# Feed-forward rounds: the row statistics of one group in four move from DVE's batch-norm instruction to second outputs of ACT's activations

## The chip, the cores and the metric

One core of one Trainium2 chip runs the whole program in one launch. The metric is the device time of that core in microseconds; the median of three runs is quoted. A profile of one further execution shows what each engine did.

## The reference, cut to what matters

The network has four stages over `x` of 4096 rows by 128 columns: graph attention, a feed-forward stage of 30 rounds, a second graph attention, and a mixture of experts. The change is in the second stage alone, which is given a layer-normed `x` and computes, 30 times:

```python
def step(h, _):
    h = h + 0.01 * jnp.tanh(h)
    h = h * jax.nn.sigmoid(h)              # silu
    mu  = jnp.mean(h, axis=-1, keepdims=True)
    var = jnp.mean(jnp.square(h - mu), axis=-1, keepdims=True)
    h = (h - mu) * jax.lax.rsqrt(var + 1e-5) * ln_w + ln_b
    h = jnp.einsum('bsc,dc->bsd', h, W) + b
    return (h, None)
```

## The kernel before

The 4096 rows are 32 blocks of 128 (the partitions). Four blocks make a group, so a round has eight groups (g = 0 to 7). Two groups make a step (p = 0 to 3, `NP` is 4), and four groups make a half (q = 0, 1; `HB` is 16 blocks). Everything stays in on-chip memory: `hN` holds h, scaled by 100 (`UP`), `tN` (2 slots) the tanh, `sN` (4 slots) the silu, `sT` the transposed silu. The centring by the mean is folded into the weights `wz`, so that a round needs of its rows only the variance.

Each engine runs its own loop of steps, in a fixed order of issue, and semaphores tie the loops together. For group g of round it:

- ACT makes the tanh (`tanh`, L571) from `hN`. POOL adds it to `hN` in place (`sum_`, L614). ACT makes the silu into `sN` (`silu`, L580). PE transposes it (`turn`, L541), ACT copies the result out of PSUM (`take_turned`, L587), and PE multiplies with `wz` (`product`, L549). One instruction of ACT or POOL covers a group, 128x512; PE works by blocks.
- DVE measures the silu by blocks with `bn_stats` (`measure`, L680), which gives counts, means and squared deviations of the even and of the odd columns. `short` joins these for the 16 blocks of a half and takes the inverse root of the variance with two Newton steps: 13 small dependent instructions (`ROOT`, L694 to L715). At last DVE writes the next h of each block from the product, that root and a constant (`affine`, L655); in the last round `result` (L671) does so into `X`.

ACT's order in step p is tanh(2p), tanh(2p+1), then the two copies of the step before, then silu(2p), silu(2p+1). DVE's order in step p is the eight `affine` of step p, then the eight `measure` of step p-1. In steps 1 and 3 the 13 instructions of `short` are laid between these one by one, the one of half 1 of the round before in step 1 and the one of half 0 of this round in step 3: the first eight stand before the `affine`, the other five before the first five `measure`. PE's order in a step is the transposes of step p-1 and then the products of step p-2.

Waits that matter here: `silu` waits for POOL's sum (`g_ready`) and for the `measure` of the group that had its slot of `sN` four groups earlier (`stats`); `tanh` waits for the `affine` of its group (`h_ready`); `measure` waits for the silu (`s_ready`).

Of the kernel before, what the change touches and what calls it, by code (L numbers as in the profile page):

```python
# [16 lines left out]
ALU = mybir.AluOpType  # L17
ACT = mybir.ActivationFunctionType
AX_X = mybir.AxisListType.X
F32 = mybir.dt.float32  # L20
# [8 lines left out]
D = 128  # L29
NB = N // P  # L30
GB = 4
NG = NB // GB
# [4 lines left out]
EPS = 1e-5  # L37
# [8 lines left out]
RSQRT_K = 0.703952253  # L46
RSQRT_C = 2.38924456
# [21 lines left out]
def rsqrt_start(v, y):  # L69

    return dict(out=y.bitcast(I32), in0=v.bitcast(I32), scalar1=-0.5, scalar2=RSQRT_MAGIC,
                op0=ALU.mult, op1=ALU.add)


def back(it, g, lag, per=NG):

    return (it, g - lag) if g >= lag else (it - 1, g - lag + per)


def wait_use(eng, sem, it, g, slots, base=0, per=NG):  # L80


    if isinstance(it, int) and it == 0 and g < slots:
        return
    eng.wait_ge(sem, it * per + (base + g + 1 - slots))
# [24 lines left out]
def network(nc, x, adj_t, wq, wk, wv, a0, ln_w, ln_b, wf, bf, a1, gate_w, gate_b, w1, w2, w3, out):  # L110
    with ExitStack() as ctx:
        def sb(name, shape, dt):
            return ctx.enter_context(nc.sbuf_tensor(name, shape, dt))
# [8 lines left out]
        work = sb("work", [P, WORK], U8)  # L122
        ps = ctx.enter_context(nc.psum_tensor("ps", [P, 8, 512], F32))

        def view(region, at, shape, dt, size):
            n = 1
            for s in shape:
                n *= s
            names = "abcd"[:len(shape)]
            flat = region[:, at:at + n * size].bitcast(dt)  # L130
            if len(shape) == 1:
                return flat
            return flat.rearrange(f"p ({' '.join(names)}) -> p {' '.join(names)}",
                                  **{names[i]: shape[i] for i in range(len(shape) - 1)})
# [32 lines left out]
        with ExitStack() as c1:  # L167
            def sem1(name):
                return c1.enter_context(nc.semaphore(name))
# [25 lines left out]
            stats = sem1("row_stats")  # L195
# [284 lines left out]
        UP = 100.0  # L480
        NP = NG // 2
        PB = 2 * GB
        NH = 2
        HB = NB // NH
        hN = view(work, 0, [NB, D], F32, 4)
        tN = view(work, 16384, [2, GB, D], F32, 4)
        sN, sT = (view(work, 20480 + i * 8192, [4, GB, D], F32, 4) for i in range(2))
# [9 lines left out]
        with ExitStack() as c2:  # L497
            def sem2(name):
                return c2.enter_context(nc.semaphore(name))
# [6 lines left out]
            s_ready = sem2("s_ready")  # L506
            stats = sem2("stats")
# [2 lines left out]
            z_psum = sem2("z_psum")  # L510
            root_chain = sem2("root_chain")
            xc = sem2("xc")
            ROOT = 13
            zero_ok = sem2("zero_ok")
            zero_out = sem2("zero_out")
            fst = ps[:, 6, 0:NH * HB * 6].rearrange("p (q b k) -> p q b k", q=NH, k=6)
            fps = ps[:, 7, 0:NH * 4 * HB].rearrange("p (q k b) -> p q k b", q=NH, k=4)
            fsec = view(work, 36864, [NH, HB, 2], F32, 4)
            fs = view(work, 38400, [NH, 7, HB], F32, 4)
# [3 lines left out]
            def rows(g):  # L523
                return slice(g * GB, (g + 1) * GB)
# [40 lines left out]
            @block.scalar  # L565
            def _(act):
                def tanh(it, g):
                    act.wait_ge(h_ready, it * NG + g + 1)

                    wait_use(act, g_ready, it, g, 2)  # L570
                    act.activation(tN[:, g % 2, :, :], hN[:, rows(g), :], ACT.Tanh, scale=1.0 / UP).then_inc(  # L571
                        t_ready, 1)

                def silu(it, g):
                    act.wait_ge(g_ready, it * NG + g + 1)

                    wait_use(act, sT_psum, it, g, 4)
                    if not (isinstance(it, int) and it == 0 and g < 4):
                        act.wait_ge(stats, it * NB + (g - 3) * GB)
                    act.activation(sN[:, g % 4, :, :], hN[:, rows(g), :], ACT.Silu, scale=1.0 / UP).then_inc(  # L580
                        s_ready, 1)

                def take_turned(it, g):
                    act.wait_ge(sT_psum, it * NG + g + 1)

                    wait_use(act, z_psum, it, g, 4)
                    act.activation(sT[:, g % 4, :, :], ps[:, 4 + g % 2, :].rearrange("p (b i) -> p b i", b=GB),  # L587
                                   ACT.Copy).then_inc(sT_ready, 1)

                def step(it, p, first=False, last=False):  # L590
                    for k in range(2):
                        if not last:
                            tanh(it, 2 * p + k)
                    for k in range(2):
                        if not (first and p < 1):
                            it1, p1 = back(it, p, 1, NP)
                            take_turned(it1, 2 * p1 + k)
                    for k in range(2):
                        if not last:
                            silu(it, 2 * p + k)  # L600

                run(act, step, ITERS, per=NP, lag=1)

# [24 lines left out]
            def _(dve):  # L628
                ch = Chain(dve, dchain)
                dve.tensor_scalar(c100, c_nat[:, :], UP, None, ALU.mult).then_inc(c_up, 1)  # L630
                for b in range(NB):
                    ch.add(dve.bn_aggr(mv[:, b, :], st6[:, b, :]))
                ch.done()
# [11 lines left out]
                def affine(it, p, c):  # L645
# [3 lines left out]
                    if c == 0:  # L649
                        dve.wait_ge(root_chain, it1 * (NH * ROOT) + (p // 2 + 1) * ROOT)  # L650
                    if b == 0:
# [8 lines left out]
                def result(p, c):  # L660
# [3 lines left out]
                    if cc == 0:  # L664
                        dve.wait_ge(root_chain, (ITERS - 1) * (NH * ROOT) + (p // 2 + 1) * ROOT)
                        ch.link(dve.tensor_scalar(fs[:, p // 2, 6, :], fs[:, p // 2, 5, :], 1.0 / UP, None, ALU.mult))
# [8 lines left out]

                def measure(it, p, c):
                    g, b = 2 * p + c // GB, c % GB
                    if b == 0:
                        dve.wait_ge(s_ready, it * NG + g + 1)
                    dve.bn_stats(fst[:, p // 2, (p % 2) * PB + c, :], sN[:, g % 4, b, :]).then_inc(stats, 1)  # L680

                def short(i, it, q):

                    d, m2, y = fs[:, q, 0, :], fs[:, q, 2, :], fs[:, q, 5, :]
                    d_ps, v_ps, w_ps, u_ps = (fps[:, q, k, :] for k in range(4))
                    st, sec = fst[:, q, :, :], fsec[:, q, :, :]
                    if i == 0:
                        dve.wait_ge(stats, it * NB + (q + 1) * HB)
                    else:

                        dve.wait_ge(root_chain, it * (NH * ROOT) + (q * ROOT + i))

                    if i == 0:
                        ins = dve.tensor_copy(sec, st[:, :, 4:6])  # L694
                    if i == 1:
                        ins = dve.tensor_tensor(d, st[:, :, 1], sec[:, :, 0], ALU.subtract)
                    if i == 2:
                        ins = dve.tensor_tensor(d_ps, st[:, :, 1], sec[:, :, 0], ALU.subtract)
                    if i == 3:
                        ins = dve.scalar_tensor_tensor(m2, st[:, :, 2], D * EPS, sec[:, :, 1], ALU.add, ALU.add)  # L700
                    if i == 4:
                        ins = dve.tensor_tensor(w_ps, d_ps, d, ALU.mult)
                    if i == 5:
                        ins = dve.scalar_tensor_tensor(v_ps, w_ps, D / 4, m2, ALU.mult, ALU.add)

                    if i == 6:
                        ins = dve.tensor_scalar(**rsqrt_start(v_ps, y))
                    up = UP * D ** 0.5
                    k, c = (RSQRT_K, RSQRT_K * RSQRT_C) if i < 10 else (0.5 * up, 1.5 * up)
                    if i in (7, 10):  # L710
                        ins = dve.tensor_tensor(w_ps, v_ps, y, ALU.mult)
                    if i in (8, 11):
                        ins = dve.scalar_tensor_tensor(u_ps, w_ps, -k, y, ALU.mult, ALU.mult)
                    if i in (9, 12):
                        ins = dve.scalar_tensor_tensor(y, u_ps, c, y, ALU.add, ALU.mult)  # L715
                    ins.then_inc(root_chain, 1)

                def step(it, p, first=False, last=False):
# [4 lines left out]
                    for i in range(2 * PB):  # L723
                        if i < ROOT and p == 1 and not first:
                            short(i, it - 1, 1)
                        if i < ROOT and p == 3 and not last:
                            short(i, it, 0)
# [561 lines left out]
        with ExitStack() as c4:  # L1289
            def sem4(name):  # L1290
                return c4.enter_context(nc.semaphore(name))
# [11 lines left out]
            stats = sem4("row_stats4")  # L1303
# [619 lines left out]
```

## Time and profile before

| | |
|---|---|
| median of three runs | 1257.72 us (1257.0 to 1257.82) |
| the profiled execution's own time | 1256.92 us |
| its span, first to last instruction | 1255.2 us |
| mean granted TensorE clock | 0.955 of full |
| the 30 rounds in the span | about 254 to 781 us |
| busy in the span | DVE 1035.7, PE 1003.3, ACT 797.8, POOL 470.3 us |

The span leaves out 1.7 us of the profiled execution's own time. A busy time is the union of an engine's instructions; two that follow each other overlap in the record, so the mean length of an instruction is more than it adds to a row of them. What it adds is read from the distance between starts.

### The profile page before, as it was taken

What the parts mean: (1) busy time and instruction counts of PE and PEld (TensorE: products, weight loads), DVE (VectorE), ACT (ScalarE), POOL (GpSimd) and SP (SyncE); (2) the same over time, 40 slices, a digit from 0 to 9 for tenths busy, and PEclk for the clock granted to TensorE, in tenths of its full rate; (3) what the DMA queues carried; (4) which work ended last, traced back from release to release, by engine and by line L of the source; (5) the groups of instructions that cost most, each with busy time, mean ns of one, the idle gap of its engine ahead of it and who ended that gap; (6) DMA issues with size and microseconds to landing.
All of it is one profiled execution on the core that took longest, in us unless ns stands there. A gap on an engine that the chain in (4) does not pass through costs nothing. (4 is left out here: it accounts for less than half of the span.)

```text
span 1255.2 us, 23460 instructions
## 1 busy us (share of the span) xinstructions
PE 1003.3 (80%) x5695; PEld 689.4 (55%) x5695; DVE 1035.7 (83%) x4295; ACT 797.8 (64%) x1349; POOL 470.3 (37%) x419
## 2 busy tenths in 40 slices
PE   1699999647777777777777775989999999998992
PEld 1455555346666666666666664944444443555661
DVE  5857877798999999999999999378898999863444
ACT  0457777357787777778777774255565646474551
POOL 0000000066565655656565663000007070667652
PEclk9899999869999999999999999589999999999996
DMA  5189999499999900000000000000016011123316
GB/s 180 48 293 390 382 377 391 164 211 207 204 199 204 196 2 0 0 0 0 0 0 0 0 0 1 1 2 1 1 40 196 1 34 35 41 78 86 86 49 205
DMA packets 121919, 135.03 MB, mean 108 GB/s; under 512 B 7509, under 2 KB 100313, under 8 KB 121856
## 3 DMA queue, kind: packets, MB, share of 16 engines
q1 hardware_dynamic: 116128, 121.62, 36.3%
q0 software_dynamic: 4576, 8.47, 2.1%
q10 hardware_dynamic: 1152, 4.19, 0.9%
q8 instruction: 28, 0.46, 0.2%
q14 instruction: 35, 0.29, 0.1%
HBM read 85.36 MB, written 49.87 MB: 108 GB/s over the span
## 5 line engine op out<-in xcount | busy, mean ns | idle before, releaser
L614 POOL TENSOR_TENSOR work<-work 128x512 f32<-128x512 f32 x240 | 302.5, 1272 | 207.2 <-ACT work L571 202.5
L655 DVE SCALAR_TENSOR_TENSOR work<-ps,work 128x128 f32<-128x128 f32 x928 | 282.1, 341 | 0.2 <-issue 0.2
L541 PE MATMUL ps<-ident,work 128*128 128x128 f32 x960 | 153.8, 290 | 155.0 <-ACT work L580 151.0
L549 PE MATMUL ps<-wz,work 128*128 128x128 f32 x1920 | 245.8, 281 | 3.5 <-DVE X L671 2.2
L1555 PE MATMUL ps<-work 128*128 128x512 f32 x512 | 235.0, 602 | 13.6 <-DVE work L1791 13.6
L549 PEld LDWEIGHTS ps<-wz,work 128*128 128x128 f32 x1920 | 232.2, 194 | 7.2 <-issue 2.5
L680 DVE BATCH_NORM_STATS2 ps<-work 128x6 f32<-128x128 f32 x960 | 216.1, 285 | 3.7 <-ACT work L580 3.6
L571 ACT ACTIVATE work<-work 128x512 f32<-128x512 f32 x240 | 150.9, 631 | 103.4 <-DVE work L655 82.6
L541 PEld LDWEIGHTS ps<-ident,work 128*128 128x128 f32 x960 | 102.6, 142 | 200.5 <-ACT work L580 116.8
L1420 ACT ACTIVATE work<-mask 128x1024 bf16<-128x1024 int8 x128 | 132.4, 1053 | 78.2 <-DVE work L1791 75.7
L1791 DVE SCALAR_TENSOR_TENSOR work<-work,FF 128x1024 f32<-128x1024 f32 x128 | 163.5, 1281 | 22.5 <-PE ps L1555 18.3
L316 PE MATMUL ps<-work,conn 128*128 128x385 bf16 x1024 | 173.4, 329 | 7.2 <-DVE conn L385 5.6
L580 ACT ACTIVATE work<-work 128x512 f32<-128x512 f32 x240 | 147.0, 630 | 22.5 <-POOL work L614 22.4
L1555 PEld LDWEIGHTS ps<-work 128*128 128x128 f32 x512 | 92.7, 191 | 123.5 <-issue 94.2
L255 ACT ACTIVATE mask<-work 128x1024 int8<-128x1024 int32 x128 | 131.8, 1052 | 35.6 <-DMA work<-in_adj_dram 35.4
L316 PEld LDWEIGHTS ps<-work,conn 128*128 128x128 bf16 x1024 | 98.0, 98 | 82.5 <-DVE conn L385 9.2
L587 ACT ACTIVATE work<-ps 128x512 f32<-128x512 f32 x240 | 128.2, 584 | 0.2
L385 DVE TENSOR_SCALAR conn<-work 128x1024 bf16<-128x1024 int32 x128 | 88.3, 690 | 48.0 <-PE ps L316 47.9
L945 POOL DMA_INDIRECT xs_d<-work x48 | 60.0, 1250 | 95.6 <-DVE work L928 75.9
L606 POOL MEMSET work<- 128x2080 f32 x1 | 1.8, 1831 | 246.4 <-POOLq L167 246.4
L1495 POOL DMA_INDIRECT y_d<-mask x79 | 77.0, 974 | 41.6 <-ACT mask L1456 21.9
L1812 DVE TENSOR_TENSOR mask<-mask,ps 128x256 f32<-128x256 f32 x79 | 33.1, 420 | 70.3 <-ACT mask L1442 70.1
(256 smaller groups left out, 1078.1 us busy)
## 6 DMA issues: line engine op xcount, KB each, us to landing
work<-in_adj_dram SPq DMA_DIRECT2D x128, 512.0 KB, 5.6
xs_d<-work SPq DMA_DIRECT2D x36, 1040.0 KB, 17.1
mask<-xs_d SPq DMA_DIRECT2D x79, 65.0 KB, 1.8
mask<-in_L_ffn_w_dram SPq DMA_DIRECT2D x2, 2048.0 KB, 11.7
mask<-y_d ACTq DMA_DIRECT2D x8, 512.0 KB, 6.6
out_dram<-X SPq DMA_DIRECT2D x8, 256.0 KB, 6.5
y_d<-mask POOLq DMA_INDIRECT x79
xs_d<-work POOLq DMA_INDIRECT x48, 2.7
```

Source lines behind the costliest of these rows:

```text
L255: act.activation(mask_at(g, c), stage[:, n % NS, :, :], ACT.Sign).then_inc(mask_done, 1)
L316: last = pe.matmul(ps[:, 4 * h + b, 0:VW], conn[:, c % NCONN, j, b * P:(b + 1) * P], split[:, c * JT + j, :], start=(c + j == 0), stop=(c ...
L541: last = pe.transpose(ps[:, 4 + g % 2, b * P:(b + 1) * P], sN[:, g % 4, b, :], ident[:, :])
L549: last = pe.matmul(ps[:, g % 4, b * D:(b + 1) * D], sT[:, g % 4, b, :], wz[:, :], start=True, stop=True)
L571: act.activation(tN[:, g % 2, :, :], hN[:, rows(g), :], ACT.Tanh, scale=1.0 / UP).then_inc(t_ready, 1)
L580: act.activation(sN[:, g % 4, :, :], hN[:, rows(g), :], ACT.Silu, scale=1.0 / UP).then_inc(s_ready, 1)
L614: pool.tensor_tensor(hN[:, rows(g), :], hN[:, rows(g), :], tN[:, g % 2, :, :], ALU.add).then_inc(g_ready, 1)
L655: ins = dve.scalar_tensor_tensor(hN[:, g * GB + b, :], ps[:, g % 4, b * D:(b + 1) * D], y, c100, ALU.mult, ALU.add)
L680: dve.bn_stats(fst[:, p // 2, (p % 2) * PB + c, :], sN[:, g % 4, b, :]).then_inc(stats, 1)
L1420: act.activation(m_bf[:, k % SLOTS, :, :], mask_v[:, s * SUP:(s + 1) * SUP, j, :], ACT.Relu).then_inc(m_ready, 1)
L1555: last = pe.matmul(ps[:, 2 * (s % 2) + h, :], hB[:, j, :], pairs[:, k % SLOTS, h * GR:(h + 1) * GR], start=(j == 0), stop=(j == NB - 1))
L1791: dve.scalar_tensor_tensor(pairs[:, k % SLOTS, :], a_bc[:, s % 2, :, :].rearrange("p h i -> p (h i)"), gamma[:, j:j + 1], m_bf[:, k % SLOT ...
```

## The change

Groups 0 and 4 of each round (`g % 4 == 0`, one in each half) are no longer measured by DVE. Their silu is made by four activations of 128x128, one for each block, each with a second output, the sum of its row (`accum_out=row_sum`). After both silus of the step, ACT runs four more activations (`square`) which take the square of (row sum - 128 times the silu), with the row sum as a per-partition bias, into the slot of `tN` that is free by then; the result isn't read, but the second output, its sum over the row, is 128 squared times the squared deviations. The next `tanh` that writes this slot (groups 2 and 6) waits for it (`squared`). DVE skips the eight `measure` of these groups, `short` joins only 12 blocks of a half, and has one more instruction (14 in place of 13), which brings the squared deviations of the other four in and waits for `squared`; four small memsets ahead of the rounds clear the columns that are no longer written. The waits of `silu` on `stats` count 24 instead of 32 blocks to a round.

```diff
-            ROOT = 13
+            squared = sem2("squared")
+            ROOT = 14
+            HM = HB - GB
...
                     wait_use(act, g_ready, it, g, 2)
+                    if g % 4 == 2:
+                        act.wait_ge(squared, it * NH + g // 4 + 1)
                     act.activation(tN[:, g % 2, :, :], hN[:, rows(g), :], ACT.Tanh, scale=1.0 / UP).then_inc(
...
+                    if g % 4 == 0:
+                        if not (isinstance(it, int) and it == 0 and g == 0):
+                            act.wait_ge(squared, it * NH + g // 4)
+                        for b in range(GB):
+                            last = act.activation(sN[:, g % 4, b, :], hN[:, g * GB + b, :], ACT.Silu, scale=1.0 / UP,
+                                                  accum_out=row_sum[:, g // 4, b:b + 1])
+                        last.then_inc(s_ready, 1)
+                        return
...
+                def square(it, g):
+                    act.wait_ge(s_ready, it * NG + g + 1)
+                    for b in range(GB):
+                        last = act.activation(tN[:, g % 2, b, :], sN[:, g % 4, b, :], ACT.Square, scale=-float(D),
+                                              bias=row_sum[:, g // 4, b:b + 1],
+                                              accum_out=row_m2[:, g // 4, b:b + 1])
+                    last.then_inc(squared, 1)
...
+                    if not last and p % 2 == 0:
+                        square(it, 2 * p)
...
+                for q in range(NH):
+                    ch.add(dve.memset(fs[:, q, 0, 0:GB], 0.0))
+                    ch.add(dve.memset(fps[:, q, 0, 0:GB], 0.0))
...
                 def measure(it, p, c):
                     g, b = 2 * p + c // GB, c % GB
+                    if g % 4 == 0:
+                        return
...
                     if i == 4:
+                        dve.wait_ge(squared, it * NH + q + 1)
+                        ins = dve.tensor_scalar(m2[:, 0:GB], row_m2[:, q, :], 1.0 / (D * D), D * EPS, ALU.mult, ALU.add)
+                    if i == 5:
                         ins = dve.tensor_tensor(w_ps, d_ps, d, ALU.mult)
```

## Rows read from the trace of the kernel before

**Rows 1.** The page, busy time of the engines: us, share of the span, instructions

```profile
PE 1003.3 (80%) x5695; PEld 689.4 (55%) x5695; DVE 1035.7 (83%) x4295; ACT 797.8 (64%) x1349; POOL 470.3 (37%) x419
```

**Rows 2.** Windows, steady stretch: stretch, us, PE, PEld, DVE, ACT, POOL busy, PEclk, DMA, GB/s

```profile
500.00:600.00 100.00, 74.19 (x573) 64.68 (x572) 99.59 (x536) 79.03 (x142) 59.99 (x48) 1.00 0.00 0
```

**Rows 3.** Waits between 430 and 780 us: total us, times, longest

```profile
ACT work L571 <- DVE work L655: 58.9, 124, 0.7
ACT work L580 <- POOL work L614: 9.7, 40, 0.3
```

**Rows 4.** Timeline of DVE, one round: start us, length us, instruction

```profile
600.38 2.16 DVE L655 SCALAR_TENSOR_TENSOR work<-ps,work 128x128 f32<-128x128 f32 x8
...
606.96 0.29 DVE L680 BATCH_NORM_STATS2 ps<-work 128x6 f32<-128x128 f32 x1
...
607.23 0.29 DVE L680 BATCH_NORM_STATS2 ps<-work 128x6 f32<-128x128 f32 x1
...
608.83 2.14 DVE L655 SCALAR_TENSOR_TENSOR work<-ps,work 128x128 f32<-128x128 f32 x8
...
617.26 2.16 DVE L655 SCALAR_TENSOR_TENSOR work<-ps,work 128x128 f32<-128x128 f32 x8
```

**Rows 5.** Timeline of ACT after the stall in round 1

```profile
286.45 1.14 ACT L571 ACTIVATE work<-work 128x512 f32<-128x512 f32 x2
...
288.53 0.63 ACT L580 ACTIVATE work<-work 128x512 f32<-128x512 f32 x1
289.68 0.63 ACT L580 ACTIVATE work<-work 128x512 f32<-128x512 f32 x1 [0.52 <-POOL work L614]
290.22 1.14 ACT L571 ACTIVATE work<-work 128x512 f32<-128x512 f32 x2
...
301.84 0.61 ACT L571 ACTIVATE work<-work 128x512 f32<-128x512 f32 x1
```

**Rows 6.** Groups of ACT by form: busy us, mean ns of one, idle before

```profile
L1456 ACT ACTIVATE mask<-ps,mask 128x128 f32<-128x128 f32 x79 | 29.1, 368 | 17.7 <-PE ps L1623 13.4 <-DMA y_d<-mask 2.5 <-issue 1.4
L1436 ACT ACTIVATE mask<-ps 128x128 f32<-128x128 f32 x79 | 21.4, 271 | 5.8 <-PE ps L1589 5.7
L837 ACT ACTIVATE work<-X,col 128x128 f32<-128x128 f32 x24 | 9.8, 479 | 0.0
L909 ACT ACTIVATE work<-work 128x4 f32<-128x4 f32 x8 | 1.6, 200 | 6.0 <-DVE work L885 5.9
L580 ACT ACT_TABLE_LOAD x1 | 1.3, 1283 | 0.0
```

**Rows 7.** Timeline of ACT, four activations in a row

```profile
911.29 1.63 ACT L837 ACTIVATE work<-X,col 128x128 f32<-128x128 f32 x4
```

**Rows 8.** Timeline of POOL between rounds 0 and 1

```profile
273.44 9.84 POOL L621 TENSOR_TENSOR X<-X,c_nat 128x512 f32<-128x512 f32 x8
```

**Rows 9.** Timeline of ACT, its last silus

```profile
768.92 1.23 ACT L580 ACTIVATE work<-work 128x512 f32<-128x512 f32 x2
```

**Rows 10.** Timeline of DVE, the end of the last round

```profile
773.23 0.19 DVE L694 COPY work<-ps 128x32 f32<-128x32 f32 x1
...
776.38 0.18 DVE L711 TENSOR_TENSOR ps<-ps,work 128x16 f32<-128x16 f32 x1
776.60 0.18 DVE L713 SCALAR_TENSOR_TENSOR ps<-ps,work 128x16 f32<-128x16 f32 x1
...
777.24 4.23 DVE L671 SCALAR_TENSOR_TENSOR X<-ps,work,X 128x128 f32<-128x128 f32 x16
```

**Rows 11.** Windows and timeline of PE where its clock fell in round 0

```profile
272.00:276.00 4.00, 1.16 (x8) 0.84 (x8) 3.80 (x22) 2.15 (x5) 3.79 (x4) 0.88 1.22 222
```

```profile
273.76 1.16 PE L541 MATMUL ps<-ident,work 128*128 128x128 f32 x8 [2.08 <-ACT work L580]
276.23 3.78 PE L549 MATMUL ps<-wz,work 128*128 128x128 f32 x16 [1.30 <-DVE work L655]
285.46 2.26 PE L541 MATMUL ps<-ident,work 128*128 128x128 f32 x8 [5.45 <-ACT work L580]
```

More of the change, by code:

```diff
@@ L512, in network @@
             xc = sem2("xc")
-            ROOT = 13
+            squared = sem2("squared")
+            ROOT = 14
+            HM = HB - GB
+            row_sum = view(work, 39296, [NH, GB], F32, 4)
+            row_m2 = view(work, 39328, [NH, GB], F32, 4)
             zero_ok = sem2("zero_ok")
@@ L577, in silu @@
                     wait_use(act, sT_psum, it, g, 4)
+                    if g % 4 == 0:
[6 more added lines that the diff above has]
+                        return
                     if not (isinstance(it, int) and it == 0 and g < 4):
-                        act.wait_ge(stats, it * NB + (g - 3) * GB)
+                        act.wait_ge(stats, it * (NH * HM) + (g - 4 - (g - 4) // 4) * GB)
                     act.activation(sN[:, g % 4, :, :], hN[:, rows(g), :], ACT.Silu, scale=1.0 / UP).then_inc(
                         s_ready, 1)
+                def square(it, g):
[5 more added lines that the diff above has]
+                    last.then_inc(squared, 1)
                 def take_turned(it, g):
@@ L685, in short @@
                     d_ps, v_ps, w_ps, u_ps = (fps[:, q, k, :] for k in range(4))
-                    st, sec = fst[:, q, :, :], fsec[:, q, :, :]
+                    st, sec = fst[:, q, GB:, :], fsec[:, q, GB:, :]
                     if i == 0:
-                        dve.wait_ge(stats, it * NB + (q + 1) * HB)
+                        dve.wait_ge(stats, it * (NH * HM) + (q + 1) * HM)
                     else:
@@ L695, in short @@
                     if i == 1:
-                        ins = dve.tensor_tensor(d, st[:, :, 1], sec[:, :, 0], ALU.subtract)
+                        ins = dve.tensor_tensor(d[:, GB:], st[:, :, 1], sec[:, :, 0], ALU.subtract)
                     if i == 2:
-                        ins = dve.tensor_tensor(d_ps, st[:, :, 1], sec[:, :, 0], ALU.subtract)
+                        ins = dve.tensor_tensor(d_ps[:, GB:], st[:, :, 1], sec[:, :, 0], ALU.subtract)
                     if i == 3:
-                        ins = dve.scalar_tensor_tensor(m2, st[:, :, 2], D * EPS, sec[:, :, 1], ALU.add, ALU.add)
+                        ins = dve.scalar_tensor_tensor(m2[:, GB:], st[:, :, 2], D * EPS, sec[:, :, 1], ALU.add, ALU.add)
                     if i == 4:
+                        dve.wait_ge(squared, it * NH + q + 1)
+                        ins = dve.tensor_scalar(m2[:, 0:GB], row_m2[:, q, :], 1.0 / (D * D), D * EPS, ALU.mult, ALU.add)
+                    if i == 5:
                         ins = dve.tensor_tensor(w_ps, d_ps, d, ALU.mult)
-                    if i == 5:
+                    if i == 6:
                         ins = dve.scalar_tensor_tensor(v_ps, w_ps, D / 4, m2, ALU.mult, ALU.add)
-                    if i == 6:
+                    if i == 7:
                         ins = dve.tensor_scalar(**rsqrt_start(v_ps, y))
                     up = UP * D ** 0.5
-                    k, c = (RSQRT_K, RSQRT_K * RSQRT_C) if i < 10 else (0.5 * up, 1.5 * up)
-                    if i in (7, 10):
+                    k, c = (RSQRT_K, RSQRT_K * RSQRT_C) if i < 11 else (0.5 * up, 1.5 * up)
+                    if i in (8, 11):
                         ins = dve.tensor_tensor(w_ps, v_ps, y, ALU.mult)
-                    if i in (8, 11):
+                    if i in (9, 12):
                         ins = dve.scalar_tensor_tensor(u_ps, w_ps, -k, y, ALU.mult, ALU.mult)
-                    if i in (9, 12):
+                    if i in (10, 13):
                         ins = dve.scalar_tensor_tensor(y, u_ps, c, y, ALU.add, ALU.mult)
```

## The prediction

> **What bounds the kernel now.** I read the page first. DVE leads the busy times with 83% of the span, and ACT stands at 64% [rows 1]. Shares over the whole span say little for a change that lies between 254 and 781 us, so I cut out a steady stretch of the rounds next. There DVE is busy 99.6% of the time, ACT 79%, PE 74%, POOL 60% [rows 2]. The waits say the same from the other side: ACT's tanh waits for DVE's `affine` (58.9 us of 350), and its silu little for POOL (9.7 us) [rows 3]. So DVE sets the pace, and taking work off it looks right. Two questions decide: how much does it take off, and how far below DVE's pace is ACT's own?
>
> DVE's pace is the distance between like rows of its timeline: `affine` of the same step stands at 600.38 and 617.26 us, 16.88 us a round; 600.38 to 608.83 is one half, 8.45 us [rows 4]. I call a half of the round the unit from here on: an even step and an odd step.
>
> ACT's own pace can't be read from the steady stretch, where it waits for DVE. It is read after the stall in round 1, when POOL had held everything up and ACT then caught up [rows 5]. From 286.45 to 301.84 us four steps passed with no wait for DVE: 3.85 us a step, 7.70 us a half. In each of these steps one wait is left, that of the second silu for POOL's sum (0.52 us in the row shown); the first silu starts 2.08 us and the second 3.23 us after the step's start. So ACT's slack against DVE is 8.44 - 7.70 = 0.74 us a half. It is not the 21% that the busy share suggests, which would be 1.8 us.
>
> **What the change takes off DVE.** It skips four `measure` in a half. Alone one adds about 0.2 us, so 0.8 us seem to go. But which four? Group 0 or 4 is the first of an even step, and it is measured in the odd step that follows, at places 8 to 11, where `short` lays its instructions. In that part a `measure` and an instruction of `short` together take 0.27 us (606.96 to 607.23) [rows 4]. `short` is a dependent chain: without cover, its instructions stand 0.22 us apart (776.38 to 776.60) [rows 10]. So the four places go from 4 x 0.27 to 4 x 0.22, the added 14th instruction costs 0.07 in its place, and DVE's half falls only from 8.44 to about 8.3 us. That is DVE's new floor: a gain of at most 0.15 us a half, 9 us in 58 halves. The wait for `squared` in `short` costs nothing: it comes two steps after the squares.
>
> **What it adds to ACT.** I price one piece first. L837 is 128x128 from on-chip memory with two per-partition operands, 0.479 us [rows 6]; four in a row take 1.63 us, so starts are (1.63 - 0.479)/3 = 0.384 us apart, and neighbours overlap by 0.095 [rows 7]. One per-partition operand is worth 0.368 - 0.271 = 0.097 us (L1456 against L1436, both from PSUM) [rows 6]. So a silu piece (no such operand) adds 0.384 - 0.194 = 0.19 us, and a square piece (one operand, the bias) 0.29 us.
>
> The second output has no row in this trace. It could be free; it could be a further small instruction behind each activation. The nearest row is the smallest activation between on-chip tiles, 128x4 at 0.200 us (L909), which at the same overlap adds 0.105 us [rows 6]. I take 0.105 for each second output and keep 0 and 0.20 (no overlap) for the range.
>
> - The four silu pieces: 4 x (0.19 + 0.105) = 1.18 us in place of one silu, 0.53 from start to start. The second silu can't start earlier than 1.15 us after the first, for POOL [rows 5]. The pieces fill that wait: 0 us. If the pieces take longer, the excess counts in full.
> - The four squares: 4 x (0.29 + 0.105) = 1.58 us at the end of the step. Nothing covers them: behind them in ACT's queue stand the tanh of the next step, for which POOL, then PE, then DVE wait. That tanh waits for `squared` too, so for the last piece to end (0.095 us beyond the overlap) and 0.04 us to react (as between dependent instructions of DVE, 776.60 less 776.38 and 0.18) [rows 10]. Sum 1.72 us.
>
> On small pieces the Trainium skill, VectorE: DVE Perf Modes, section on the trn2 errata, says that memory latency is exposed between instructions and so paid once for each, with 224 + FD cycles for ScalarE. That would be about 293 ns for a bare 128-column piece, an estimate from the page's figures; were the pieces paid in full, four squares with a pointer would take more than my sum by about 0.4 us. The trace agrees on the length but shows the 0.095 us overlap, so I don't take it.
>
> A half then has an even step of 3.85 + 1.72 = 5.57 and an odd one of 3.85: 9.42 us in place of 8.44. ACT is the bound, and DVE, at 8.3, waits for it.
>
> **The sum**, against the profiled execution (1256.92 us):
> - From the tanh at 286.45 us [rows 5] to the end of the last silu, 768.92 + 1.23 = 770.15 us [rows 9], are 483.7 us, 115 steps, 57 of them even ones. After: 115 x 3.85 + 57 x 1.72 = 442.8 + 98.0 = 540.8. **+57.1 us.**
> - The squares in step 0 of round 1, just before this stretch: **+1.7 us.**
> - Round 0: DVE's first normalising sets the pace there and takes up part of the delay; following the steps through, POOL's last sum, behind which its 9.84 us of additions to X stand [rows 8], comes about 2.4 us later, the memsets with it: **+2.4 us.**
> - The end: DVE had been behind ACT, from 770.15 to the end of the rounds at 777.24 + 4.23 = 781.47, 11.3 us [rows 10]. With DVE waiting, what is left after the last silu is four `measure` (0.9), the step with `short` (777.24 - 773.23, and 0.2 for the 14th) and 16 results (4.2): 9.3 us. **-2.0 us.**
>
> Together +59.2: **1316 us**. The median of the runs shown is 0.8 us above the profiled execution's time, less than I can tell, so it stands. Later stages aren't touched.
>
> **Bounds of the unknowns.** Second outputs free and no wait for `squared`: squares 1.16 us, 442.8 + 66.1 - 483.7 = +25.2, the other terms +0.7: 1283 us. Second outputs at 0.20 us with the activations still overlapped: pieces 1.56 us (0.41 over the wait), squares 1.96 + 0.04, together 2.41 us a half: 57 x 2.41 = 137.4, +96.5 and +3.4: 1357 us. Nothing overlaps: pieces 4 x (0.285 + 0.20) = 1.94 (0.79 over), squares 4 x (0.382 + 0.20) + 0.04 = 2.37, together 3.16: +139.2 and about +5: 1401 us.
>
> **The rivals.**
> - *Second outputs cost their full length* (1335 to 1401 us, at 1357 most likely). For it: an activation's sum is complete only at its last element, so a read of it might not start early. Against it: L837 shows that ACT starts one activation before the one ahead has ended. Chance 0.20.
> - *Second outputs are nearly free* (1283 to 1300 us). Nothing in the trace speaks for or against. Chance 0.10.
> - *Square needs another function table.* A table load is 1.28 us (L580) [rows 6]; there is one in all the rounds, so tanh, silu and copy share a table. Two loads a half, there and back, are 2.57 us, 59 times: 152 us more, 1468 us. The Trainium skill, ScalarE: Activation LUTs, section on table sets, names relu, copy, identity and abs as the cheap functions in every set; that the copy needs no load here agrees, and for Square no row here shows it. Square is as simple as these. Chance 0.04.
> - *Faster: ACT keeps under DVE's pace.* ACT's slack is 0.74 us a half now, 0.6 against DVE's new floor. If the squares add less than 0.6 us in all, DVE's 8.3 us rules and the time is about 1257 - 9 = 1248 us. That needs 0.15 us for a square with its operand and second output; the cheapest such row gives 0.29 for the activation alone. It would also come if ACT's 3.85 us step held waits that vanish in the steady state; but the waits in it are for POOL, whose two sums follow the tanh in any state. Chance 0.03, and 0.01 that the two nearly cancel.
> - *PE's clock falls.* PE works about 6.3 us a half [rows 2], 67% of 9.42 in place of 74%, and its longest idle time grows by about the 1.72 us that the silus behind the squares come later, less what the work itself shifts, to 2 us. In round 0 the clock fell after idle times of 2.08 and 1.3 us around 1.16 us of work [rows 11]. With the clock down, a step's products took 3.78 and its transposes 2.26 us [rows 11], 12.1 us a half, more than the 9.42: PE would then be busy all the time, and it is by being busy that it came back there. I expect at most an occasional dip, and with it 1320 to 1370 us at worst. Chance 0.05.
>
> **How the numbers follow.** The forecast (1300 to 1335 us) has 0.57, the rivals 0.20, 0.10, 0.04, 0.04 and 0.05. The range of eight in ten is 1290 to 1370 us: it takes in the dear second outputs up to where the overlap goes too, and leaves out the table, the faster case and the ends. A measurement of this kernel tells 0.2% from no change. Slower by over 0.2%: 0.96, within it 0.01, faster 0.03.
>
> **What would show it.** In the rounds ACT should be near 90% busy with no wait for `affine`; DVE should wait for ACT's silu before `measure`; tanh to tanh should alternate between about 5.6 and 3.85 us; the second silu of an even step should follow the pieces with almost no wait for POOL; the four squares should take near 1.6 us, and records of second outputs near 0.2 us should stand behind the pieces, or the pieces be longer. If the half stays near 8.3 us, I was wrong on what a square adds; if even steps are over 6.3 us, on the second outputs or their overlap.

## The result, and the profile after

The changed kernel takes 1314.34 us (median of four runs, 1311.85 to 1314.68) against 1257.40 us before: a ratio of 1.0449, with a 95% interval of 1.043 to 1.0467. It is 57 us slower; the forecast was 1316. The profiled execution's own time is 1314.32 us and its span 1312.6 us, 57.4 more than before.

The page and the steady window answer to [rows 1] and [rows 2].

```profile
PE 1033.9 (79%) x5695; PEld 731.5 (56%) x5695; DVE 1064.0 (81%) x4119; ACT 922.3 (70%) x2249; POOL 467.9 (36%) x419
```

```profile
500.00:600.00 100.00, 72.08 (x523) 65.67 (x523) 95.09 (x451) 93.81 (x293) 52.49 (x42) 0.91 0.00 0
```

ACT is busy 94% of the stretch in place of 79%. DVE's share hardly falls, but it now contains idle time and, as shown below, an instruction that only waits. PE's granted clock is 0.91 in place of 1.00: in about every second half it falls for some 4 us to the lower of its two levels (0.50 from 604 to 606 us, behind an idle time of PE of 1.99 us that ended at 602.45 us). What ACT does with its time is seen in the timeline of one half of a round: an odd step from 599.54 us, an even one from 603.39 us (start, length, instruction).

```profile
599.54 1.15 ACT L577 ACTIVATE work<-work 128x512 f32<-128x512 f32 x2
600.59 1.06 ACT L609 ACTIVATE work<-ps 128x512 f32<-128x512 f32 x2
601.69 0.63 ACT L594 ACTIVATE work<-work 128x512 f32<-128x512 f32 x1
602.85 0.63 ACT L594 ACTIVATE work<-work 128x512 f32<-128x512 f32 x1 [0.53 <-DVE ps L709]
603.39 1.14 ACT L577 ACTIVATE work<-work 128x512 f32<-128x512 f32 x2
604.43 1.06 ACT L609 ACTIVATE work<-ps 128x512 f32<-128x512 f32 x2
605.53 0.31 ACT L588 ACTIVATE work<-work 128x128 f32<-128x128 f32 x1
605.75 0.19 ACT L588 ACTIVATION_READ_ACCUMULATOR work<-work 128x1 f32 x1
605.84 0.29 ACT L588 ACTIVATE work<-work 128x128 f32<-128x128 f32 x1
...
606.77 0.63 ACT L594 ACTIVATE work<-work 128x512 f32<-128x512 f32 x1
607.31 0.39 ACT L600 ACTIVATE work<-work 128x128 f32<-128x128 f32 x1
607.60 0.19 ACT L600 ACTIVATION_READ_ACCUMULATOR work<-work 128x1 f32 x1
607.70 0.39 ACT L600 ACTIVATE work<-work 128x128 f32<-128x128 f32 x1
...
608.98 1.15 ACT L577 ACTIVATE work<-work 128x512 f32<-128x512 f32 x2
```

Three readings. First, the odd step takes 603.39 - 599.54 = 3.85 us, the very pace that ACT had after the stall in round 1 of the kernel before [rows 5], and with the same single wait. The even step takes 608.98 - 603.39 = 5.59 us. Second, each second output is an instruction of its own, a read of the accumulator with a record of 0.19 us that adds only 607.70 - 607.60 = 0.10 us to the queue. Third, the wait of 0.53 us before the second silu is put down to DVE here. That is the profile's guess: the silu waits for several semaphores, and the `measure` that it asks for lies more than a step back. POOL's two sums ran from 600.25 for 2.49 us, so to 602.74, 0.11 us before the silu; in b2_no_second_output below all 34 of these waits are put down to POOL.

```profile
600.25 2.49 POOL L638 TENSOR_TENSOR work<-work 128x512 f32<-128x512 f32 x2 [3.02 <-ACT work L577]
```

The waits between 430 and 780 us, answering to [rows 3]: the 58.9 us for which tanh waited for `affine` are gone, and DVE waits for ACT's silu.

```profile
ACT work L594 <- DVE ps L709: 18.4, 35, 0.5
...
DVE ps L709 <- ACT work L594: 10.1, 37, 0.3
```

The terms of the sum, each measured in the same way as it was forecast:

| term | forecast | measured |
|---|---|---|
| round 0 and the squares of round 1, step 0: start of the tanh that stood at 286.45 us | +2.4 and +1.7 | 290.60: +4.15 |
| from there to the end of the last silu (483.7 us before) | +57.1 | 828.27 - 290.60 = 537.67: +54.0 |
| from the last silu to the end of the rounds (11.3 us before) | -2.0 | 837.64 - 828.27 = 9.37: -1.95 |
| the rest of the program | 0 | 1312.6 - 837.64 = 474.96 against 473.73: +1.2 |
| together | +59.2 | +57.4 |

The rows of the last steps, answering to [rows 9, 10], from which 828.27 and 837.64 come:

```profile
827.64 0.63 ACT L594 ACTIVATE work<-work 128x512 f32<-128x512 f32 x1 [0.53 <-DVE ps L709]
```

```profile
833.41 4.23 DVE L698 SCALAR_TENSOR_TENSOR X<-ps,work,X 128x128 f32<-128x128 f32 x16
```

One row of DVE was not expected. The 14th instruction of `short`, a tensor_scalar on four columns, takes 0.80 us in the steady state:

```profile
605.80 0.80 DVE L732 TENSOR_SCALAR work<-work 128x4 f32<-128x4 f32 x1
606.52 0.34 DVE L682 SCALAR_TENSOR_TENSOR work<-ps,work 128x128 f32<-128x128 f32 x1
```

It ends at 606.60 us. The timeline of POOL in the changed kernel has the sums that run at that moment, from 604.08 to 606.58 us:

```profile
604.08 2.50 POOL L638 TENSOR_TENSOR work<-work 128x512 f32<-128x512 f32 x2 [1.34 <-ACT work L577]
```

It is so in nearly every half. Of its 60 executions (shortest, median and longest in ns):

```profile
L732 DVE TENSOR_SCALAR work<-work x60: 156/810/827, 272.8 to 830.6; 128x4 f32<-128x4 f32 x60
```

### The profile page after: what moved, and what is told of

The parts are those of the page before. It is cut to its first block and busy times, and to the rows that moved or that the text cites. A ratio compares the mean times of both kernels' runs of the same rounds, so it can differ in the third digit from the quotient of the medians.

```text
span 1312.6 us, 24273 instructions
## 1 busy us (share of the span) xinstructions
PE 1033.9 (79%) x5695; PEld 731.5 (56%) x5695; DVE 1064.0 (81%) x4119; ACT 922.3 (70%) x2249; POOL 467.9 (36%) x419
## 5 line engine op out<-in xcount | busy, mean ns | idle before, releaser
L545 PE MATMUL ps<-ident,work 128*128 128x128 f32 x960 | 162.4, 304 | 184.4 <-ACT work L594 131.4
L553 PE MATMUL ps<-wz,work 128*128 128x128 f32 x1920 | 274.9, 305 | 0.0
L553 PEld LDWEIGHTS ps<-wz,work 128*128 128x128 f32 x1920 | 266.2, 222 | 0.0
L545 PEld LDWEIGHTS ps<-ident,work 128*128 128x128 f32 x960 | 114.7, 153 | 221.2 <-ACT work L594 84.5
L709 DVE BATCH_NORM_STATS2 ps<-work 128x6 f32<-128x128 f32 x720 | 163.1, 289 | 23.6 <-ACT work L594 23.2
L577 ACT ACTIVATE work<-work 128x512 f32<-128x512 f32 x240 | 137.3, 618 | 17.0 <-DVE work L668 14.6
L594 ACT ACTIVATE work<-work 128x512 f32<-128x512 f32 x180 | 113.5, 630 | 33.5 <-DVE ps L709 27.3
L600 ACT ACTIVATE work<-work 128x128 f32<-128x128 f32 x240 | 92.5, 386 | 0.0
```

What stands on the lines that cost most here:

```text
L545: last = pe.transpose(ps[:, 4 + g % 2, b * P:(b + 1) * P], sN[:, g % 4, b, :], ident[:, :])
L553: last = pe.matmul(ps[:, g % 4, b * D:(b + 1) * D], sT[:, g % 4, b, :], wz[:, :], start=True, stop=True)
```

## The experiments

Each kernel ran beside the kernel before on the same chip, which took 1257.40 to 1258.24 us there; ratios are against that, with 95% intervals. The questions are what the bound would be without the squares, what holds the 14th instruction, what the parts of a square cost, and what a version gives that moves less work.

**a1_no_squares.** The squares are cut to one tiny activation.

```diff
-                    for b in range(GB):
-                        last = act.activation(tN[:, g % 2, b, :], sN[:, g % 4, b, :], ACT.Square, scale=-float(D),
...
+                    act.activation(tN[:, g % 2, 0, 0:1], sN[:, g % 4, 0, 0:1], ACT.Square,
+                                   scale=-float(D)).then_inc(squared, 1)
```

> The changed kernel with the four squares of each half cut to one activation of 128x1 (the squared deviations of groups 0 and 4 are a constant, so the output is not the reference's); the silu pieces, their second outputs and the shorter measuring stay. Theory (ACT's own step is 3.85 us and the pieces lie in the wait for POOL): ACT drops out as the bound, even and odd steps of ACT differ by no more than 0.3 us, and DVE's floor decides. With the added tensor_scalar (L732) at 0.07 us that floor is about 8.3 us a half, 1248 us in all. Rival seen in the trace after: L732 is held while POOL's sum runs (0.80 us where it ended with POOL); if it is held here too, a half takes up to 8.95 us and the time is up to 1286 us. Rival 2: the pieces themselves cost 0.6 us a half in ACT, and ACT still has no slack: 1257 us or more with DVE waiting for the silu.

Measured: 1249.84 us, ratio 0.9937 (0.9921 to 0.9954). The timeline of DVE, at the starts of `short` in two halves:

```profile
500.42 0.18 DVE L721 COPY work<-ps 128x24 f32<-128x24 f32 x1
...
501.79 0.16 DVE L730 TENSOR_SCALAR work<-work 128x4 f32<-128x4 f32 x1
...
508.72 0.18 DVE L721 COPY work<-ps 128x24 f32<-128x24 f32 x1
```

A half is 8.30 us, the floor that was worked out, and the time is 1.8 us over the forecast for it. ACT is not the bound, as its tanh waits for `affine` again:

```profile
ACT work L577 <- DVE work L680: 27.4, 75, 0.4
```

So the silu pieces with their row sums cost no time here, the squares are the loss, and all that the skipped measures gave DVE, net of the added 14th instruction, was 0.15 us a half. One part of the expectation missed: even steps of ACT took 4.40 us and odd ones 3.88 us on average, 0.5 us apart in place of at most 0.3. DVE paces both, so this says nothing on what the pieces cost. The tensor_scalar took 0.16 us, not 0.80: POOL was idle when its turn came (its sums ran to 501.11 and from 502.97).

**a2_no_squares_psum.** The added instruction reads a constant from PSUM in place of an immediate.

```diff
+            eps_t = ps[:, 7, 448:448 + GB]
...
-                        ins = dve.tensor_scalar(m2[:, 0:GB], row_m2[:, q, :], 1.0 / (D * D), D * EPS, ALU.mult, ALU.add)
+                        ins = dve.scalar_tensor_tensor(m2[:, 0:GB], row_m2[:, q, :], 1.0 / (D * D), eps_t, ALU.mult, ALU.add)
```

> As a1_no_squares, but the added instruction of short is a scalar_tensor_tensor whose second input lies in PSUM, in place of a tensor_scalar between two on-chip tiles. If the tensor_scalar is held by POOL, this one takes 0.16 us always, and the time is 1248 us (floor of DVE 8.3 us a half) whatever a1_no_squares gives. If the length of L732 had another cause (its 4 columns, the wait for squared), it stays long and both kernels take the same time.

Measured: 1255.15 us over ten runs (1253.0 to 1256.03), ratio 0.9976 (0.9966 to 0.9986). This misses: the instruction took 0.15 us as expected, but the kernel is 5 us slower than a1_no_squares. In its timeline DVE's first `affine` of every second half starts 0.76 us after the last `measure` records in place of 0.59 us, about 0.18 us a round, and 29 rounds of that are 5 us. What DVE waits for there the profile doesn't say; the place is where the loop turns. It was not settled. As the tensor_scalar was not held in a1_no_squares, this pair said nothing on the hold.

**a3_no_squares_g2.** As a2_no_squares_psum, but groups 2 and 6 go to ACT, so that the skipped measures are those of an even step of DVE.

```diff
                 def measure(it, p, c):
...
-                    if g % 4 == 0:
+                    if g % 4 == 2:
                         return
```

> As a2_no_squares_psum, but ACT has groups 2 and 6 instead of 0 and 4, so DVE skips four measures that no instruction of short is laid between. Theory (it matters which measures go: 0.05 us saved each where short is interleaved, 0.2 us each where it is not): DVE's half is 7.7 us, ACT's 7.7 to 7.8, and the time is 1215 to 1222 us. Rival (a measure is worth the same anywhere): the same time as a2_no_squares_psum. The squared deviations are a constant here too, so the output is not the reference's.

Measured: 1219.96 us, ratio 0.9700 (0.9683 to 0.9716). DVE's timeline, the starts of `short` in two halves:

```profile
501.37 0.18 DVE L722 COPY work<-ps 128x24 f32<-128x24 f32 x1
...
509.17 0.18 DVE L722 COPY work<-ps 128x24 f32<-128x24 f32 x1
```

A half is 7.80 us. The same number of skipped measures is worth 35 us more than in a2_no_squares_psum and 30 us more than in a1_no_squares, where they lie where no dependent instruction needs their cover. Of the 35, 5 us are the open difference between those two. ACT has no wait for `affine` left there, so 7.8 us is also the step pace of ACT (twice 3.85, and the tiny activation).

**a4_psum_only.** The complete change, with the added instruction of a2_no_squares_psum.

> The changed kernel, complete, with only the added instruction of short replaced as in a2_no_squares_psum. Theory (ACT's queue bounds, DVE has 0.4 us a half to spare): the same time as the changed kernel within 2 us, 1314, though DVE's instruction falls from 0.80 to 0.16 us. Rival (the held instruction is part of the loss): 0.65 us a half less, 1276 us.

Measured: 1314.89 us, ratio 1.0458 (1.044 to 1.0475): no difference to the change. The instruction stands at the same place and takes 0.15 us, while POOL's sums run:

```profile
605.85 0.15 DVE L734 SCALAR_TENSOR_TENSOR work<-work,ps 128x4 f32<-128x4 f32 x1
```

```profile
604.13 2.50 POOL L639 TENSOR_TENSOR work<-work 128x512 f32<-128x512 f32 x2 [1.34 <-ACT work L578]
```

Over all 60 executions (ns) it stays short:

```profile
L734 DVE SCALAR_TENSOR_TENSOR work<-work,ps x60: 148/151/157, 272.9 to 830.5; 128x4 f32<-128x4 f32 x60
```

So the long record is neither the four columns nor a semaphore, since the waits are the same, and it costs nothing while ACT is the bound.

**c1_two_inputs.** As a4_psum_only, with the constant in the on-chip memory outside PSUM, so that both inputs are there.

```diff
-            eps_t = ps[:, 7, 448:448 + GB]
+            eps_t = view(work, 39360, [GB], F32, 4)
```

> The changed kernel, complete, with the added instruction of short as a scalar_tensor_tensor whose two inputs both lie in on-chip tiles outside PSUM (in a4_psum_only one lay in PSUM, and the instruction took 0.15 us at a time when POOL's sum ran). Theory (what is held is any DVE instruction that needs a second way into that memory while POOL's sum runs, the tensor_scalar between two such tiles among them): 0.8 us again, ending with POOL's sum; the time 1314 as for the changed kernel. Rival (only the tensor_scalar is held): 0.15 us, the time 1314.

Measured: 1313.74 us (two runs), ratio 1.0443 (1.0423 to 1.0464). The instruction is held again, from 604.94 to 605.74 us, and POOL's sums end at 603.22 + 2.50 = 605.72:

```profile
604.94 0.80 DVE L734 SCALAR_TENSOR_TENSOR work<-work 128x4 f32<-128x4 f32 x1
```

```profile
603.22 2.50 POOL L639 TENSOR_TENSOR work<-work 128x512 f32<-128x512 f32 x2 [1.34 <-ACT work L578]
```

```profile
L734 DVE SCALAR_TENSOR_TENSOR work<-work x60: 152/804/815, 271.9 to 829.7; 128x4 f32<-128x4 f32 x60
```

With the three variants at one place (medians 0.81, 0.15 and 0.80 us) the hold is shown: a DVE instruction with both its inputs outside PSUM, or the tensor_scalar between two such tiles, waits for the end of POOL's. The Trainium skill, SBUF — State Buffer, section on who interferes with whom, states this: DVE in a two-port mode, which tensor_scalar can enter, or with two SBUF inputs while the GpSimd instruction reads SBUF, shares a port pair with GpSimd as an exclusive lock, and the later one blocks in full. (SBUF is the on-chip memory outside PSUM, GpSimd is POOL.) The traces agree: the later instruction, DVE's, ends 0.02 us after POOL's, and with one input from PSUM it takes 0.15 us.

**c2_g2_tensor_scalar.** a3_no_squares_g2, where DVE is the bound, with the tensor_scalar back.

> a3_no_squares_g2 (groups 2 and 6 on ACT, squares cut, the squared deviations a constant) with the added instruction as the tensor_scalar of the change again. In a3_no_squares_g2 it stands at 502.74 us while POOL's sum runs from 501.11 to 503.62 us. Theory (it is held to the end of POOL's instruction, and here DVE is the bound): 0.4 to 0.9 us a half more, 1240 to 1270 us. Rival (the loops shift against each other until it meets POOL idle, as in a1_no_squares, or the hold is covered): 1220 us.

Measured: 1223.19 us, ratio 0.9723 (0.9707 to 0.974). That is 3 us over a3_no_squares_g2, with intervals that overlap. The theory's price was far too high, the rival nearly right: the loops moved against each other until only the tail of the hold was left.

```profile
504.72 0.22 DVE L731 TENSOR_SCALAR work<-work 128x4 f32<-128x4 f32 x1
```

```profile
502.40 2.51 POOL L635 TENSOR_TENSOR work<-work 128x512 f32<-128x512 f32 x2 [1.46 <-ACT work L577]
```

POOL ends at 504.91 and the instruction at 504.94 us. It starts 0.19 us before POOL ends; in a3_no_squares_g2 it started 0.88 us before (at 502.74 us, POOL's sums ran to 503.62). It takes 0.22 and 0.25 us in turn, against 0.15: a hold of 0.07 to 0.10 us a half, of which at most 3 us show in the time.

**b1_scratch.** The squares write to a tile of their own, and tanh doesn't wait for them.

```diff
-                    if g % 4 == 2:
-                        act.wait_ge(squared, it * NH + g // 4 + 1)
...
-                        last = act.activation(tN[:, g % 2, b, :], sN[:, g % 4, b, :], ACT.Square, scale=-float(D),
+                        last = act.activation(junk[:, b, :], sN[:, g % 4, b, :], ACT.Square, scale=-float(D),
```

> The changed kernel, complete, with the squares written to a tile of their own, so that the tanh of groups 2 and 6 does not wait for them. Theory (that wait costs the last piece's end beyond the overlap and the reaction, 0.13 us a half): 59 x 0.13 = 8 us less than the changed kernel, 1306 us. Rival (the wait is free, since the tanh could not start earlier for other reasons): 1314 us.

Measured: 1306.52 us, ratio 1.0387 (1.0369 to 1.0404), 7.8 us less than the change, as forecast. From the first square to the tanh behind are 1.54 us in place of 1.67. Its row of the second silu names POOL, as do most such rows there:

```profile
602.30 0.39 ACT L601 ACTIVATE work<-work 128x128 f32<-128x128 f32 x1
...
603.84 1.13 ACT L576 ACTIVATE work<-work 128x512 f32<-128x512 f32 x2
...
607.06 0.63 ACT L593 ACTIVATE work<-work 128x512 f32<-128x512 f32 x1 [0.52 <-POOL work L639]
```

**b2_no_second_output.** The squares keep their bias and lose `accum_out`.

> The changed kernel with the four squares of each half kept, their bias too, but without their second output (the squared deviations are a constant, so the output is not the reference's). Theory (each second output adds 0.095 to 0.105 us to ACT's queue, all of it on the path): an even step falls from 5.55 to about 5.15 us, 59 x 0.39 = 23 us less, 1291 us. Rival (the read is free and the square itself is long): 1314 us. Rival 2 (the read costs its recorded 0.19 us): 1269 us.

Measured: 1293.98 us, ratio 1.0284 (1.0267 to 1.0301), 20.4 us less than the change against 23 expected. Square to tanh is 1.30 us:

```profile
602.42 1.26 ACT L600 ACTIVATE work<-work 128x128 f32<-128x128 f32 x4
603.72 1.15 ACT L577 ACTIVATE work<-work 128x512 f32<-128x512 f32 x2
```

0.37 us for four reads, 0.09 us each; the four squares alone have starts (1.26 - 0.386)/3 = 0.29 us apart, as the rows of L837 and L1456 had promised [rows 6, 7].

**b3_pe_fill.** Each transpose is done twice, to keep PE busier.

```diff
-                    for b in range(GB):
+                    for b in [*range(GB), *range(GB)]:
                         last = pe.transpose(ps[:, 4 + g % 2, b * P:(b + 1) * P], sN[:, g % 4, b, :], ident[:, :])
```

> The changed kernel, complete, with PE doing every transpose of the rounds twice, which fills its idle time by about 0.5 us a group. Theory (PE is off the path, and its lower granted clock in the rounds, 0.91 in place of 1.00, costs nothing): the granted clock rises to 0.95 or more and the time stays within 3 us of 1314. Rival (the dips of the clock cost a part of the 57 us): the time falls by more than 3 us with the clock up. Rival 2 (PE's answer is nearly late for ACT's copies): the time grows.

Measured: 1318.23 us, ratio 1.0471 (1.0453 to 1.0488), whose interval overlaps that of the change. The clock in the stretch from 500 to 700 us is 1.00 in place of 0.91 (the changed kernel's row first, then this one's; PE's busy time is the first number behind the length):

```profile
500.00:700.00 200.00, 144.00 (x1029) 131.35 (x1028) 190.31 (x897) 187.03 (x577) 107.26 (x86) 0.91 0.00 0
500.00:700.00 200.00, 164.88 (x1368) 151.84 (x1369) 190.25 (x897) 186.53 (x573) 107.06 (x87) 1.00 0.00 0
```

Nothing is gained. Added transposes could hide a gain, but the traces leave no room for one: between 430 and 740 us ACT, the bound, has no wait for PE in either kernel. So the dips cost nothing. The median is 3.9 us over that of the change, outside the 3 us that were expected; in the profiled executions the rounds end at 838.75 and 837.64 us, so about 1.1 us of it is in the rounds. The rest lies in stages that the edit doesn't touch, and no run explains it.

**b4_spread.** A complete version built on what the trace shows: one block a step goes to ACT, the last of the step, whose measure has no part of `short` beside it; its square lies one step later between the two silus, where ACT waits for POOL.

```diff
+                    if g % 2:
...
+                        act.activation(sN[:, g % 4, 0:3, :], hN[:, g * GB:g * GB + 3, :], ACT.Silu, scale=1.0 / UP)
+                        act.activation(sN[:, g % 4, 3, :], hN[:, g * GB + 3, :], ACT.Silu, scale=1.0 / UP,
+                                       accum_out=row_sum[:, g // 4, (g // 2) % 2:(g // 2) % 2 + 1]).then_inc(s_ready, 1)
...
                         if not last:
                             silu(it, 2 * p + k)
+                        if k == 0 and not (first and p < 1):
+                            it1, p1 = back(it, p, 1, NP)
+                            square(it1, p1)
...
-                    if g % 4 == 0:
+                    if c == 7:
                         return
```

> A version that moves less and to other places, complete: in each step ACT takes only the last block of the second group (a piece of 128x128 with its row sum behind a silu of 128x384), its square is laid one step later between the two silus, where ACT waits 0.53 us for POOL, and goes to a tile of its own; DVE skips that measure, the last of the step, where short is not interleaved; the added instruction of short reads its constant from PSUM. Theory: ACT's step is 3.85 + 0.19 = 4.04 us, a half 8.1; DVE's half is 8.44 - 2 x 0.2 + 0.07 = 8.1; so 0.3 us a half less than before, 1238 to 1244 us. Rival (the wait for POOL is not free room, since the square delays the second silu and with it the next tanh): ACT's half is over 8.44 us and the time is 1257 us or more.

Measured: 1244.39 us, ratio 0.9887 (0.987 to 0.9903): 14 us faster than the kernel before, and just over the upper end of what was expected. In ACT's timeline the square with its read stands in the wait, of which 0.28 us are left (in three steps of four; in the fourth no wait is left):

```profile
505.81 0.63 ACT L593 ACTIVATE work<-work 128x512 f32<-128x512 f32 x1
506.34 0.39 ACT L601 ACTIVATE work<-work 128x128 f32<-128x128 f32 x1
506.64 0.19 ACT L601 ACTIVATION_READ_ACCUMULATOR work<-work 128x1 f32 x1
507.11 0.52 ACT L589 ACTIVATE work<-work 128x384 f32<-128x384 f32 x1 [0.28 <-POOL work L639]
```

Two halves of DVE, from one start of `short` to the next but one, take 513.75 - 497.41 = 16.34 us, 8.17 a half against the 8.1 expected and 8.44 before:

```profile
497.41 0.19 DVE L725 COPY work<-ps 128x28 f32<-128x28 f32 x1
...
513.75 0.19 DVE L725 COPY work<-ps 128x28 f32<-128x28 f32 x1
```

This version differs from the change in several ways at once: it moves two blocks a half in place of four, it moves them to other places, and its squares go to a tile of their own. How much of the 70 us between the two kernels each is worth was not measured apart. An estimate from b1_scratch: a square adds 1.54/4 = 0.385 us at the end of a step, so two a half would have taken 0.77 us, as much as ACT's whole slack of 0.74.

**c3_spread_tensor_scalar.** b4_spread with the tensor_scalar of the change.

> b4_spread with the added instruction as the tensor_scalar of the change. It stands at 506.94 us there, just after POOL's sum ends at 506.92, or just at its end at 515.15. Theory (the PSUM constant is needed only where POOL runs at that moment): within 3 us of b4_spread, 1244 us. Rival (it is held for up to one POOL instruction, 1.25 us, in every half): 1260 us or more.

Measured: 1244.78 us, ratio 0.9893 (0.9875 to 0.9911), the same. The instruction took 0.16 us in the steady stretch: it meets POOL idle.

## Why the prediction was right, point by point

- *ACT's own pace is 3.85 us a step.* Right, and the reading that decided. Odd steps took 3.85 and 3.77 us in two neighbouring halves, even ones 5.59 and 5.51 against 5.57. Over the stretch a half is 537.67/57.5 = 9.35 us against 9.42. The stretch came out 3.1 us under its term. Three small errors are in it: the squares, 0.05 us a half too dear (57 x 0.05 = 2.9 us); the odd steps, 3.81 us on average in place of 3.85, about 2 us in all; and the pieces, which took about as much back (next points). That these two cancel is luck.
- *DVE gains only 0.15 us a half.* Right, as shown by a1_no_squares (8.30 us, 1249.84 us in all) and by the 30 us between it and a3_no_squares_g2. But the price of the 14th instruction, 0.07 us, was wrong for the kernel as changed: it was 0.72 us in DVE's queue (605.80 to 606.52) where POOL ran. This step failed without a consequence, since DVE had time to spare (a4_psum_only). It was given without looking at what POOL does then.
- *The silu pieces are free.* Nearly: they took 606.77 - 605.53 = 1.24 us, and 1.31 in the neighbouring half, against the 1.15 us of room. Without its squares an even step takes 5.59 - 1.67 = 3.92 us or 5.51 - 1.67 = 3.84, 0.07 us more than the odd step behind it. The term that stood at nothing was 0.07 us a half.
- *The squares add 1.72 us.* 1.67 measured (607.31 to 608.98). Its parts: the squares 0.29 us apart (b2), the reads 0.09 each (b2) against 0.105 taken from the smallest activation, the wait for `squared` 0.13 us (b1) against 0.14.
- *The rivals.* Dear second outputs: excluded, their 0.19 us record overlaps its neighbours by half, and b2 puts their price at 0.09. Nearly free ones: excluded by b2, 20 us. Another table: the rounds have one load, as before. Faster because ACT keeps up: excluded, an even step is 1.7 us over the odd one. PE's clock: here the prediction missed. It expected at most an occasional dip, and one came in about every second half (0.91 in the window), with PE's longest idle time at 2.0 us as forecast; b3 shows that they cost nothing, so the miss had no consequence.
- *Round 0 and the end.* 4.15 and -1.95 us against 4.1 and -2.0.

Still open: the 5 us between a1_no_squares and a2_no_squares_psum, the part of b3_pe_fill's 3.9 us that lies outside the rounds, how much of b4_spread's gain is place and how much amount, and the 1.2 us in stages that the change doesn't touch, which is within what repeated runs differ by.

## What to carry to other kernels

Read how much slack an engine has from a stretch where it was not held by the bound, such as the catching up after a stall, not from its busy share: ACT seemed to have 1.8 us a half and had 0.74. A removed instruction is worth its time only where nothing dependent needed its cover, so choose which ones to remove by what is laid between them. Added work goes first where the receiving engine waits inside its own order: b4_spread, with two blocks a half and each square in such a wait, was 14 us faster, and the change, with four blocks a half and their squares in a row at the end of a step, 57 us slower (place and amount were not told apart).

## What the runs showed of the hardware that was not expected

- A second output of an ACT activation is a separate accumulator read: a record of 0.19 us that adds 0.09 to 0.10 us to the queue.
- A DVE instruction of four columns took 0.80 us while POOL's sum ran, whether a tensor_scalar between on-chip tiles outside PSUM or an instruction with two inputs there, and 0.15 us with one of the two in PSUM. Where DVE was the bound, the loops shifted until the hold was 0.07 to 0.10 us (c2).
- PE's granted clock dipped to 0.50 in about every second half (0.91 on average) in rounds where PE was busy 72% of the time with one idle time of 1.4 to 2.0 us a half; not every such idle time was followed by a dip (none between 506 and 522 us, with 1.54 and 1.84 us idle). It stayed up (1.00) at 82% with a longest idle time near 1.35 us (b3), and before the change at 74% with idle times near 1.1 us.
